# A loop of two turns in the first layer, written out as fourteen turns with constants

## The edit

On each of the four engines the loop over pairs of turns becomes a Python loop, which writes fourteen turns into the program one behind the other. Turn number, semaphore values, addresses and the parity of the buffers are constants in each. The order of the work on each engine stays the same.

```diff
@@ ScalarE @@
-            with act.Fori(0, NS // 2 - 1) as pair:
-                i = pair * 2 + 1
-                for d in range(2):
-                    load_x(i + d + 1)
-                    steps(i + d, 1 - d, True, True)
+            for i in range(1, NS - 1):
+                load_x(i + 1)
+                steps(i, i % 2, True, True)
@@ GpSimd; VectorE (dve) and TensorE (pe) in the same way @@
-            with pool.Fori(0, NS // 2 - 1) as pair:
-                i = pair * 2 + 1
-                for d in range(2):
-                    steps(i + d, 1 - d, True, True)
+            for i in range(1, NS - 1):
+                steps(i, i % 2, True, True)
```

## The computation

```python
h = layernorm(x) * (1 + ca) + sa                    # ca, sa, ga, ...: from c @ wmod, one row for each of the 16 samples
t = tanh(h @ W1.T + b1)
e = exp(t @ w2.T + b2 - max)                        # one score a token
ctx = cumsum(e * h) / cumsum(e)                     # over the tokens
x = x + ga * tanh(concat(ctx, h) @ Wc.T + bc)
h = layernorm(x) * (1 + cb) + sb
probs = softmax(h @ gate_w.T);  top 2 of 8 experts
d1 = (h @ A1[e].T) @ B1[e].T * 2                    # rank 16, likewise d3
act = silu(h @ w_gate.T + d1) * (h @ w_up.T + d3)
x = x + gb * (sum of weight * act @ w_down.T + low-rank part with A2, B2)
# second layer: linear attention with 16 heads, then a gated mix of each token with the one before it
```

## Baseline

| | before |
|---|---|
| median of three runs | 2405.18 us (2403.33 to 2405.7) |
| the profiled execution | 2402.21 us, span 2400.5 us |
| TensorE (PE) busy | 2134.4 us, 89% |
| VectorE (DVE) busy | 1482.6 us, 62% |
| ScalarE (ACT) busy | 1040.4 us, 43% |
| GpSimd (POOL) busy | 645.5 us, 27% |
| mean granted clock of TensorE | 0.96 |

### One profiled run, no edit

One profiled execution on the slowest core, in us unless ns is written; L12 is line 12 of the kernel. 1 busy time (PEld: TensorE's weight loads), 2 busy tenths in 40 slices (PEclk: granted clock), 3 DMA queues, 4 the chain that ended last, 5 costly groups with the idle time before them and its releaser, 6 DMA issues. The chain is left out here.

```text
span 2400.5 us, 32074 instructions
## 1 busy us (share of the span) xinstructions
PE 2134.4 (89%) x11280; PEld 1729.7 (72%) x11280; DVE 1482.6 (62%) x2681; ACT 1040.4 (43%) x1654; POOL 645.5 (27%) x460
## 2 busy tenths in 40 slices
PE   4599999999999999999999999956888888888865
PEld 4478787787787877877787787745677767767653
DVE  1566666576666666666666666523576776777764
ACT  1444444444444443344444344314555554554522
POOL 0033232333333322332333333320132232232211
PEclk9799999999999999999999999977999999999987
DMA  3100000000000000000000000010101111011010
GB/s 106 64 1 10 10 18 11 10 18 11 9 18 11 10 18 7 13 10 10 19 10 10 19 10 10 10 46 23 36 27 45 36 37 45 28 45 36 19 36 18
DMA packets 16607, 55.46 MB, mean 23 GB/s; under 512 B 3232, under 2 KB 3744, under 8 KB 16160
## 3 DMA queue, kind: packets, MB, share of 16 engines
q10 hardware_dynamic: 11520, 41.95, 4.9%
q1 hardware_dynamic: 4896, 11.06, 1.4%
HBM read 36.23 MB, written 16.78 MB: 22 GB/s over the span
## 5 line engine op out<-in xcount | busy, mean ns | idle before, releaser
L458 POOL TENSOR_TENSOR a_silu<-a_silu,a_route_w_spread 128x512 f32<-128x512 f32 x128 | 171.3, 1338 | 602.4 <-ACT a_silu L388 602.4
L388 ACT ACTIVATE a_silu<-a_bank 128x512 f32<-128x512 f32 x256 | 152.7, 596 | 326.3 <-PE a_bank L849 302.9
L462 POOL TENSOR_TENSOR a_act_sum<-a_silu 128x512 f32<-128x512 f32 x128 | 176.0, 1375 | 233.7 <-DVE a_silu L710 233.7
L399 ACT CAST a_act_sum_hi<-a_act_sum 128x512 fp32r<-128x512 f32 x128 | 79.1, 618 | 279.2 <-POOL a_act_sum L462 277.8
L702 DVE TENSOR_TENSOR a_silu<-a_bank,a_silu 128x512 f32<-128x512 f32 x128 | 88.1, 689 | 125.1 <-PE a_bank L52 104.9
L716 DVE TENSOR_TENSOR a_act_sum_lo<-a_act_sum,a_act_sum_hi 128x512 fp32r<-128x512 f32 x128 | 87.6, 685 | 105.7 <-ACT a_act_sum_hi L399 105.6
L706 DVE TENSOR_TENSOR a_act_lo<-a_silu,a_act_hi 128x512 fp32r<-128x512 f32 x128 | 124.3, 971 | 43.2 <-ACT a_act_hi L392 43.2
L50 PE MATMUL a_bank<-a_h_hi,a_Wg_hi 128*128 128x512 f32 x256 | 112.4, 439 | 11.0 <-issue 11.0
L710 DVE TENSOR_TENSOR a_silu<-a_bank,a_silu 128x512 f32<-128x512 f32 x128 | 87.4, 683 | 41.4 <-PE a_bank L849 40.2
L1106 POOL TENSOR_TENSOR b_mix_k_lo<-b_mix_k,b_mix_k_hi 128x1024 fp32r<-128x1024 f32 x16 | 42.5, 2654 | 254.7 <-ACT b_mix_k_hi L1237 254.7
L847 PE MATMUL a_bank<-a_u_hi,a_B_hi 128*128 128x512 f32 x256 | 108.1, 422 | 0.5 <-ACT a_silu L388 0.5
(11 more groups left out here) (328 smaller groups left out, 6136.6 us busy)
## 6 DMA issues: line engine op xcount, KB each, us to landing
a_x<-in_x ACTq DMA_DIRECT2D x16, 512.0 KB, 3.9
mid<-a_x ACTq DMA_DIRECT2D x16, 512.0 KB, 2.7
b_x<-mid ACTq DMA_DIRECT2D x16, 512.0 KB, 3.3
b_x_back<-mid ACTq DMA_DIRECT2D x16, 512.0 KB, 3.3
out<-b_x_back ACTq DMA_DIRECT2D x16, 512.0 KB, 2.7
m_w<-in_wmod SPq DMA_DIRECT2D x2, 1536.0 KB, 7.6
a_x<-in_Wc SPq DMA_DIRECT2D x1, 512.0 KB, 4.2
a_x<-in_Wg SPq DMA_DIRECT2D x1, 512.0 KB, 3.2
```

The costliest lines, as they stand in the source:

```text
L388: act.activation(sg[:, j, :], gate_ps[:, :], ACT.Silu).then_inc(s["silu"], 1)
L458: pool.tensor_tensor(sg[:, 1, :], sg[:, 1, :], rwbs[:, p, 1, :], ALU.mult).then_inc(s["sw"], 1)
L462: pool.tensor_tensor(cb[:, :], sg[:, 0, :], sg[:, 1, :], ALU.add).then_inc(s["comb"], 1)
```

## Forecast, written ahead of the run

The prediction took the first layer to be bound by TensorE, with six jumps back costing 12.5 us and constants adding nothing: 2405.2 - 12.5 = 2392.7 us. It predicted 2393 us, from 2389 to 2399 us in 8 cases of 10.

## Measured

Change in run time: -0.61%.

| | before | after |
|---|---|---|
| median | 2406.39 us (2403.33 to 2410.74, 6 runs) | 2392.41 us (2390.15 to 2398.06, 6 runs) |
| the profiled execution | 2402.21 us, span 2400.5 us | 2398.06 us, span 2396.2 us |
| last transposes of turn 0 to those of turn 14 | 1309.73 us | 1295.27 us |
| from there to the end of the span | 886.4 us | 897.4 us |
| mean granted clock of TensorE | 0.96 | 0.955 |

The ratio is 0.9939, with a 95% interval of 0.9925 to 0.9953: faster by 14.0 us in the medians. The six executions of before here are the three known ahead of the change and three more.

What follows compares the result with a forecast made beforehand.

Steps and rivals of the forecast that it cites:

- The forecast of the jumps themselves: First layer's loop: six jumps back cost TensorE about 2.1 us each, 12.5 us in all, which the change removes.
- The control within the loop: First layer's loop: first product starts 0.79 us after the last transposes without a jump, 2.88 us with one.
- The step that failed: First layer's pass boundaries: other engines are far enough ahead not to give back the 2.1 us per jump.
- Nothing but the jump differs: First layer's two compared turn boundaries: only the jump differs, and without it no operand is late.
- Constants instead of register values: First layer's turns: replacing register values by constants should add nothing to the gain.
- the masks wait: TensorE's first-layer waits on masks: 8.0 us in thirteen register turns, 0.6 us each, against 0.5 us in turn 0.
- The rival that didn't come: First layer's fourteen turns: instruction supply loses 1.5 us each, adding 21 us, about 2414 us; slower by over 0.2%: 0.03.

## Looking back

### Why the prediction was right in size, and where one of its steps was wrong

**The main cause.** The kernel is 14.0 us faster, because no engine jumps back any more at the six pass boundaries, where each jump made TensorE wait until its code was brought in again. On TensorE, six "issue" waits of 11.0 us in all are gone, and the six turns that began with a jump are 13.1 us shorter; 12.6 us of that is their excess over a turn of the same loop without a jump (92.56 us). The forecast was 12.5 us, a time of 2392.7 us; measured were 2392.41 us.

**Where luck helped.** The forecast of the jumps themselves was right within 0.1 us, but the agreement of the whole time within 0.3 us is partly luck. The time before was taken as 2405.2 us and is 2406.39 us with more executions; the gain was 14.0 us and not 12.5 us; the two differences cancel. And the unchanged rest of the program varies by 11 us from one profiled execution to another.

**The control within the loop.** The forecast compared two boundaries between turns in the kernel before: 0.79 us from the last transposes to the next product without a jump, 2.88 us with one. It took the difference, 2.1 us, times six. With the jumps gone, the distance is 0.79 us at the same places. A comparison inside one trace, with everything equal but the suspect, gave the size almost exactly. The gap that the profile calls "issue" (1.84 us) is a little less than the loss (2.1 us), since without a jump the product starts 0.25 us before the end that the profile gives the transposes (485.09 against 485.34), and that overlap is lost as well.

**The step that failed.** The prediction said that one jump costs TensorE about 2.1 us, and that the other engines are far enough ahead not to give the time back. "Nothing but the jump differs" was true, but it is the jump of four engines. With TensorE alone written out, only 4.1 us of the 14.5 us in these turns were gained: ScalarE still jumped, its first silu of the turn came 1.6 to 1.8 us late (6.3 to 6.5 us after the last transposes instead of 4.7 us), and TensorE waited up to 1.2 us for it at each of the six boundaries. With the other three engines written out and TensorE left in its loop, nothing was gained. With TensorE and ScalarE together written out, the fourteen turns took 1297.2 us, against 1296.1 us with all four written out, on the same chip, and 1309.7 us in the kernel before. So there are two costs side by side at each boundary, 2.1 us of TensorE and about 1.3 us of ScalarE behind it, and the longer hides the shorter. VectorE's jump, with 2.1 to 2.6 us of idle time, of which 0.3 us stand there without a jump too, is hidden by the slack behind it. The total came out right because the change takes the loop from all four at once, and the comparison of two boundaries had measured all four together.

**Constants instead of register values.** "Should add nothing" was nearly right. Turns with register values and no jump last 92.56 us, turns with constants 92.48 us; the 0.08 us stays when TensorE and ScalarE have constants and only VectorE and GpSimd keep their loops, and is gone when only TensorE uses registers. That is 1.1 us over fourteen turns, which the forecast had put at nothing. A loop of three passes of four turns, with register values in twelve of fourteen turns but two jumps instead of six, gained 8.9 us in these turns, which is four jumps at 2.1 us and little else.

**The rest of the 14.5 us.** In the kernel before, VectorE stops for 0.17 us in the middle of one search for the top experts in every second turn, always at the same instruction, and TensorE waits 0.7 instead of 0.5 us for the masks. That is 1.3 us in seven turns. In the changed kernel such a stop comes in two turns of fourteen, 0.24 us inside the search in one and 0.35 us just behind it in the other, and these take 0.5 us back. In both traces an 8 KB packet of instructions starts 0.7 us after each of these stops, and in turns without a stop there is none at that place. So the stops look like VectorE going on from one block of its code to the next; no experiment shows it. The prediction read the masks wait as 0.6 us on average and didn't see that it alternated. With these terms the sum closes: 12.6 + 1.1 + 1.3 - 0.5 = 14.5 us.

**The rival that didn't come.** The way to a slower kernel was that fourteen turns of new code starve TensorE of instructions. The trace shows the opposite: no issue wait at all in these turns, and the queue of 16 KB packets, whose traffic changes with TensorE's program alone, moves 47 packets instead of 59 from 230 to 1480 us, two fewer for each jump. A run with seven single-pass loops, where the loop's end test stays but is never taken backwards, took 1295.0 us for the fourteen turns and lost nothing at the pass boundaries; so it is the jump taken that costs, not the branch instruction. At each of the six jumps of the kernel before, the trace has a 16 KB packet of instructions that starts while TensorE's branch is being carried out, and the first product follows 2.5 to 2.7 us after the packet's start. The Trainium skill, on the page "Runtime: NRT & Kernel Launch", section "Instruction fetch mechanics", says that an engine's instructions stream in sequentially in blocks of 16 KiB, and that a taken branch to a place outside the two blocks at hand forces a fetch before work goes on. The traces agree with that rule at these six jumps, and differ on the two blocks: in the second layer of the changed kernel TensorE jumps back twice over a loop of three turns, 1623 recorded instructions or more than six blocks of 256, its branch takes only 0.22 to 0.24 us, and no instruction packet moves.

**A jump isn't always dear.** The second layer has a loop of its own that no edit touched. TensorE's two jumps back there were made with a fetch in the three kernels that kept TensorE's first loop (the branch took 3.4 to 3.7 us) and without one in the five that had its turns written out or in single-pass loops (0.21 to 0.24 us). With the fetch they cost TensorE nothing in the kernel before, as it still had products to work through, and 2.3 us each in the kernel with three passes of four turns (turns of 46.5 and 46.4 us instead of 44.2 and 44.1 us). The loop's code is the same in all eight, and only its place in the program differs. Which places are good was not tried.

**The surplus of the whole time.** On a second chip the whole kernel gained 23 us (ratio 0.9905, 0.9885 to 0.9925), while the fourteen turns gained 13.7 us. Most of the rest goes with TensorE's granted clock, 0.954 on average before and 0.9585 after on that chip: over all executions 0.001 of it goes with 1.75 us, and at equal clock the gain is estimated at 14.0 us. Likewise TensorE alone written out gained 10.2 us in the whole time, 4.1 us in the turns and an estimated 6.5 us at equal clock. The part after the turns lasted between 886 and 897 us over the eight kernels profiled, with 152 to 180 us of it at the lower clock level.

**What stays open.** Whether the loops also make the clock lower, more often than straight code does, or whether the executions differed by chance, was not tried. Nor was the 0.08 us split between VectorE and GpSimd.

### What to carry to other kernels

Look for "issue" waits at the first instruction of a loop pass and compare that boundary with one inside the pass: the difference, times the number of jumps taken, is what writing the loop out on all engines can bring. Without such waits it may bring nothing: the jumps of the second layer's loop cost TensorE no time that can be seen in seven traces of eight. Moving a loop by editing the code ahead of it can change that, so look at the later loops again after such an edit. Then write it out on every engine whose jump can reach the bottleneck, as the costs lie side by side, and taking away only the longest brings only its lead over the next: here 4.1 us of 14.5 us. Where the whole program scatters by as much as the change brings, measure the changed stage by marks that occur once a turn, and compare whole times at equal granted clock.

### What the runs showed of the hardware

- A jump back in the first layer's loop cost 1.7 to 2.3 us of idle time on TensorE, whether the body had two turns or four. When TensorE alone was written out, ScalarE stood idle 2.0 to 2.3 us at it (0.44 us without a jump), and when ScalarE was too, VectorE 2.1 to 2.6 us (0.3 us without). An end test that falls through cost nothing that can be seen (0.79 us between the same two instructions with and without it).
- TensorE's branch instruction took 3.3 to 3.9 us with a fetch of code, 0.21 to 0.24 us when it jumped back without one, and 0.07 to 0.08 us when it fell through.
- The longer program moved fewer instruction bytes in the changed turns (0.77 instead of 0.97 MB on q8, and 0.25 instead of 0.52 MB on q14). On q8 a larger part of the saving came in the second layer (21 packets instead of 40), where the unchanged loop was no longer fetched again.
- After one jump in the kernel with only three engines written out, eight products in a row followed each other at 0.43 us instead of 0.23 us, which made that turn 96.1 us instead of 94.4 to 94.9 us. It was a fall of the clock: TensorE had run at a granted clock of 1.00, stood idle 1.87 us at the jump, and began its products again; then the granted clock was 0.50, the lower level of 1.2 GHz, before it was back at 1.00. Of all the jumps in the first layer, in all traces, this is the only one with such a fall. The stretch in columns of busy time of PE, PEld, DVE, ACT and POOL, then granted clock, DMA share and GB/s:

```profile
1142.00:1145.00 3.00, 3.00 (x9) 2.32 (x8) 1.07 (x2) 0.34 (x1) 0.00 (x0) 0.50 0.41 156
```

In its timeline, the first rows of the slow products:

```profile
1141.01 0.49 PE L50 MATMUL a_bank<-a_h_hi,a_Wg_hi 128*128 128x512 f32 x1 [1.87 <-issue]
...
1141.83 0.63 PE L50 MATMUL a_bank<-a_h_hi,a_Wg_hi 128*128 128x512 f32 x1
1142.26 0.63 PE L51 MATMUL a_bank<-a_h_lo,a_Wg_hi 128*128 128x512 f32 x1
1142.68 0.63 PE L52 MATMUL a_bank<-a_h_hi,a_Wg_lo 128*128 128x512 f32 x1
```
